# A message-passing layer on one core: eight of 104 groups take their gathered rows from x ahead of the pass

## The chip, the core and the metric

One NeuronCore of a Trainium2 chip runs the whole kernel. The metric is the device time of one execution in microseconds, lower is better. Engines by their names in the profile: PE (TensorE), DVE (VectorE), ACT (ScalarE), POOL (GpSimd) and SP (SyncE, which here only issues DMAs). PEld is PE's loading of weights. Every engine works through its own instructions in order and waits on semaphores that others raise.

## The reference

6250 nodes with 256 features, 106250 edges sorted by destination. Cut to what matters:

```python
h = relu(layernorm(x))                                  # 6250 x 256
xf = layernorm(h @ ntm_w.T + ntm_b, norm_g, norm_b)     # 6250 x 128
cat = concatenate((xf[src], xf[dst], rbf @ rtm_w.T + rtm_b))
m = gelu(layernorm(cat @ l1_w.T + l1_b, ln_g, ln_b)) @ l2_w.T + l2_b
out = x + segment_sum(m, dst) @ mtn_w.T
```

The product with `l1_w` falls into three blocks, so that `xf[src]` and `xf[dst]` enter as rows of two tables over the nodes: P (for the source) and Q (for the destination).

## The kernel before

**The head (0 to 95 us)** makes P and Q. Nodes go in 13 chunks of 512 through a pipeline of 18 steps (`over_steps`, L837): DVE takes mean and variance of the rows of x (L1036 to L1051), ACT scales and applies relu (L931 to L946), PE transposes (L888 to L900), multiplies by `ntm_w` (L884), ACT copies the result twice, once squared (L971, L973), PE multiplies by both blocks of `l1_w` and sums the squares over features (L910 to L920), and ACT and DVE scale P and Q, which SP stores to DRAM (L1138). All of x stays in SBUF in `x_s`. POOL clears the accumulator `acc` (L1190) and then waits until P is stored.

**The pass** walks over the edges in order: 832 tiles of 128 edges, eight tiles to a group, two groups to a pair, 52 pairs (`over_pairs`, L343: eight pairs written out, a loop over 42, two written out). Groups 2p and 2p+1 (h = 0 and 1) make pair p. The destinations of a group lie in a window of 80 nodes. For pair p:

- POOL (`pass_gpsimd`, L394) issues one indirect DMA per tile: 128 rows of P, 512 bytes each, into `gath`. It may run four groups ahead: it waits for the z add of group g-4 (L402). SP (`pass_sync`, L357) loads the indices of the next pair (L354), edge features and the window's rows of Q (L364, L366), loads a unit of x (L293) and stores a unit of the result (L299).
- DVE (`pair`, L522) adds the gathered rows to the product in PSUM, half a group at a time (z, L465), makes the one-hot matrix of destinations of group 2p+2+h (L424), works out the inverse standard deviation in 12 small steps (`rstd_step`, L470), adds the sums of the pair before to `acc` (L440 for counts times `l2_b`, L447 for messages), normalises h = 0 (`normalise`, L495, the steps of h = 1 between its operations), then h = 1, and last adds a unit of x to its result (`add_x_unit`, L322, the out_u line L330).
- ACT (`pair`, L603) squares z with a sum per tile (L589), copies the sums of the pair before (L577), copies the transposed one-hot of group 2p+2+h (L569), copies a unit of `acc` (L309), and applies gelu (L600).
- PE (`pair`, L679) transposes the one-hot of group 2p+2 (L642), makes the messages of the pair before (L676), then the product for group 2p+2 (L654: Q rows and edge features by the transposed one-hot, called the first product below); transposes and product for 2p+3 (the second product); the result of a unit (L319); and the sums over edges of group 2p and 2p+1 (L667), each tile's beside a count matmul with a matrix of ones (L669).

So the order of each engine's work is written out by hand, and the next pair's products are made a pair ahead. If the windows should not hold (they do for these inputs), further passes would run; they cost nothing here.

Of the kernel before, what the change touches and what calls it, by code (L numbers as in the profile page):

```python
# [31 lines left out]
P = 128  # L32
# [5 lines left out]
CT = 4  # L38
# [7 lines left out]

LAG_STATS, LAG_RELU, LAG_TRANSPOSE, LAG_Y, LAG_PQ, LAG_SCALE = range(6)
STEPS = CHUNKS + LAG_SCALE
HEAD_STEPS = LAG_SCALE + 1
LOOP_STEPS = (FULL_CHUNKS - HEAD_STEPS) // 2 * 2  # L50

# [10 lines left out]
HEAD_PAIRS, TAIL_PAIRS = 8, 2  # L62
# [11 lines left out]
assert UNITS == PAIRS  # L74
assert NODES + WIN <= TABLE_ROWS and WINDOWS * WIN <= TABLE_ROWS
# [4 lines left out]
N_CONSTS = 5  # L80
# [6 lines left out]
def bass_gnn_layer(nc, x, src, dst, rbf_t, ntm_w, ntm_b, rtm_w, rtm_b, norm_g, norm_b,  # L87
                   l1_w, l1_b, ln_g, ln_b, l2_w, l2_b, mtn_w, out):
    with ExitStack() as ctx:
# [6 lines left out]
        def sem(name):  # L96
# [11 lines left out]
        ones_bf = sb("ones_bf", [P, P], BF16)  # L108
        iota_s = sb("iota_s", [P, WIN])
        ntm_s = sb("ntm_s", [FEAT, HID])  # L110
        l1_s = sb("l1_s", [FEAT, 3 * FEAT])
        rtm_s = sb("rtm_s", [FEAT, P])
        l2_s = sb("l2_s", [FEAT, FEAT])
        mtn_s = sb("mtn_s", [P, 2, FEAT])
        cols = sb("cols", [P, 8])
        lng_b = sb("lng_b", [P, FEAT])
        lnb_b = sb("lnb_b", [P, FEAT])
        ntm_t = sb("ntm_t", [P, 2, FEAT])
        l1_t = sb("l1_t", [P, 3, FEAT])
        ab_t = sb("ab_t", [P, 2 * FEAT])  # L120
        vec_rep = sb("vec_rep", [P, 3, P])
# [6 lines left out]
        x_s = sb("x_s", [P, NODE_TILES, HID])  # L128
# [5 lines left out]
        pq_s = sb("pq_s", [P, 2, CT, 2 * FEAT])  # L134


        src_s = sb("src_s", [P, 2, 2 * GT], I32)
        dst_i = sb("dst_i", [P, EDGE_TILES], I32)
# [16 lines left out]
        ssum = sb("ssum", [P, 2, 2 * GT])  # L155
        nt = sb("nt", [P, 3, 2 * GT])
# [3 lines left out]
        out_u = sb("out_u", [UNIT, 4, HID])  # L160

# [11 lines left out]
        res_ps = oht_ps[:, 512:512 + HID]  # L173
        ht_ps = oht_ps[:, :].rearrange("p (k n) -> p k n", k=2)
        y_ps = agg_ps[:, 0, :]
        ss_ps = agg_ps[:, 1, :]
        win_ps = agg_ps[:, 0, 0:6 * WIN].rearrange("p (s n) -> p s n", s=2)
# [25 lines left out]
        x_in = [sem("x_in0"), sem("x_in1")]  # L203
# [37 lines left out]
        agg_added = sem("agg_added")  # L241
        pass_sems = [s_ready, oht_ready, oht_copied, *src_in, *rbf_in, *q_in, pre_ready,
                     gather_turn, sum_ready, ssum_ready, nt_step, norm_step, z_ready, gelu_ready, agg_ready,
                     sums_copied, msg_ready, agg_added]
# [56 lines left out]
        def copy_acc_unit(act, u, slot, again):  # L301

            if not again:
                act.wait_ge(agg_added, 4 * (min(u + 2, PAIRS) if isinstance(u, int) else u + 2))
# [38 lines left out]
        def over_pairs(eng, pair):  # L343

            for p in range(HEAD_PAIRS):
                pair(p, p % 2, p == 0, p >= 2, False)
# [10 lines left out]
        def pass_sync(sp, results=False):  # L357
# [28 lines left out]
            over_pairs(sp, pair)  # L386
# [7 lines left out]
        def pass_gpsimd(pool, results=False):  # L394

            def pair(p, par, first, warm, last):
                pool.wait_ge(src_in[par], slot_loaded(p, par))
                for h in range(2):
                    g = 2 * p + h

# [4 lines left out]
                    for t in range(GT):  # L405
                        if last and g * GT + t >= REAL_TILES:
# [4 lines left out]
                                ap=src_s[:, par, h * GT + t:h * GT + t + 1].bitcast(U32), axis=0),  # L411
                        ).then_inc(gathered[par][h][t // (GT // 2)], 16)
            over_pairs(pool, pair)

        def msg_ps(h):
            return win_ps[:, h, 2 * WIN:3 * WIN]

        def pass_vector(dve, results=False):
# [14 lines left out]
            def add_count_term(g, h, start):  # L433
# [3 lines left out]
                if not (isinstance(g, int) and g == 0):  # L437
                    dve.wait_ge(agg_added, 2 * g)
                window = acc[:, bass.ds(start, WIN)]
                nc.vector.scalar_tensor_tensor(window, win_ps[:, h, WIN:2 * WIN], cols[:, 5:6], window,  # L440
                                               ALU.mult, ALU.add).then_inc(agg_added, 1)

            def add_messages(g, h, start):

                dve.wait_ge(agg_added, 2 * g + 1)
                window = acc[:, bass.ds(start, WIN)]
                nc.vector.tensor_tensor(window, window, msg_ps(h), ALU.add).then_inc(agg_added, 1)  # L447

            def add_sums(g, h):
                start = window_start(g)  # L450
                add_count_term(g, h, start)
                add_messages(g, h, start)

            def add_gathered(p, par, h, warm):
# [4 lines left out]
                if warm:  # L459
                    dve.wait_ge(gelu_ready, 2 * g - 6)  # L460
                for a in range(2):
                    t = slice(a * HALF, (a + 1) * HALF)
                    unread = EDGE_TILES - REAL_TILES if isinstance(p, int) and (p, h, a) == (PAIRS - 1, 1, 1) else 0
                    dve.wait_ge(gathered[par][h][a], HALF * slot_loaded(p, par) - 16 * unread)
# [5 lines left out]
            def rstd_step(p, par, h, n):  # L470
# [3 lines left out]
                tiles = slice(h * GT, (h + 1) * GT)  # L474
                var, y, t = nt[:, 0, tiles], nt[:, 1, tiles], nt[:, 2, tiles]
                if n == 0:
                    dve.wait_ge(ssum_ready, 2 * p + h + 1)
                    ins = nc.vector.tensor_scalar(var, ssum[:, par, tiles], 1.0 / FEAT, EPS, ALU.mult, ALU.add)  # L478
# [16 lines left out]
            def normalise(p, par, h, beside_rstd):  # L495
# [4 lines left out]
                for a in range(2):  # L500
                    for t in range(a * HALF, (a + 1) * HALF):
                        if beside_rstd:
# [3 lines left out]
                            z[:, par, h, t, :], z[:, par, h, t, :], nt[:, 1, h * GT + t:h * GT + t + 1],  # L506
# [14 lines left out]

            def pair(p, par, first, warm, last):  # L522
                if last:

                    for h in range(2):
                        add_gathered(p, par, h, warm)
                        if h == 1:
                            for before in range(2):
                                add_sums(2 * p - 2 + before, before)
                        for n in range(NT_STEPS):  # L530
# [25 lines left out]
            over_pairs(dve, pair)  # L556
# [6 lines left out]
        def pass_scalar(act, results=False):  # L563
            def copy_one_hot(g, h, reused):
# [762 lines left out]
```

## Time and profile before

| | us |
|---|---|
| median of three runs (1166.85 to 1167.31) | 1167.3 |
| the profiled execution | 1167.64 |
| its span, first to last instruction | 1165.7 |
| busy in the span: PE, DVE, ACT, POOL | 914.1, 854.2, 582.0, 794.0 |

The span is what the profile sees; about 1.9 us of an execution lie around it. Engines overlap, so busy times don't add up to the span, and PE's busy time counts matmuls whose modelled ends overlap. The mean TensorE clock granted was 0.734 of 2.4 GHz; it has two levels, 0.5 and 1.0.

### The profile page before, as it was taken

How to read it: one execution, taken by the hardware profiler on the slowest of the kernel's cores; microseconds unless marked ns; L12 is line 12 of the kernel's file. 1: busy time of each engine (PE TensorE's matmuls, PEld its weight loads, DVE VectorE, ACT ScalarE, POOL GpSimd, SP SyncE). 2: the span in 40 equal slices, each digit the busy share in tenths (PEclk: the TensorE clock that was granted, in tenths of full speed). 3: DMA queues.
4: the chain of work that ended last, by engine and by line, in shares of the span. 5: the costliest groups of instructions: out<-in, count | busy, mean ns of one | idle time of the engine just before them, and what ended most of it. 6: DMA issues, size and time to landing. Idle time of an engine off the chain costs nothing.

```text
span 1165.7 us, 24271 instructions
## 1 busy us (share of the span) xinstructions
PE 914.1 (78%) x5779; PEld 829.7 (71%) x5779; DVE 854.2 (73%) x3155; ACT 582.0 (50%) x2288; POOL 794.0 (68%) x847
## 2 busy tenths in 40 slices
PE   5994788787878788777788788878887778878784
PEld 4784787777867677676677687777776777767673
DVE  6763777868686868777786868686877768686864
ACT  4883454454545454545445454545454454545442
POOL 3005777777777777777777777777777777777760
PEclk9996666777687867868766767676767777686755
DMA  7333222232232323232223223232323232232320
GB/s 245 107 91 101 77 69 86 80 88 82 82 85 74 93 72 95 73 87 81 87 79 83 84 78 89 72 94 73 93 74 92 74 89 79 81 86 73 92 75 18
DMA packets 84257, 100.08 MB, mean 86 GB/s; under 512 B 26948, under 2 KB 67464, under 8 KB 84216
## 3 DMA queue, kind: packets, MB, share of 16 engines
q0 software_dynamic: 26592, 54.51, 17.1%
q1 hardware_dynamic: 56472, 44.98, 12.9%
q10 hardware_dynamic: 1152, 0.13, 0.1%
q8 instruction: 14, 0.23, 0.1%
q14 instruction: 27, 0.22, 0.1%
HBM read 86.68 MB, written 12.88 MB: 85 GB/s over the span
## 4 chain that ended last, share of the span: by engine, by line
DVE 31%; POOL 28%; issue 22%; DMA 9%; PE 6%; DVEq 3%; ACT 0%; POOLq 0%; SPq 0%; ACTq 0%
POOL gath L408 28%; DVE z L505 10%; DMA gath<-p_table,src_s 8%; DVE nt L488 3%; DVE nt L490 3%; DVE nt L492 3%; DVE z L465 3%; PE agg_ps L885 2%; DVEq L431 2%; DVE z L514 2%; PE pre_ps L912 1%; DVE nt L485 1%; DVE nt L478 1%; DVE onehot L424 1%; DVE acc L440 1%
## 5 line engine op out<-in xcount | busy, mean ns | idle before, releaser
L408 POOL DMA_INDIRECT gath<-p_table,src_s x831 | 784.4, 944 | 338.3 <-issue 239.5
L667 PE MATMUL agg_ps<-onehot,gel 128*128 128x80 f32 x1664 | 366.3, 364 | 114.3 <-ACT gel L600 106.4
L667 PEld LDWEIGHTS agg_ps<-onehot,gel 128*128 128x128 f32 x1664 | 336.4, 252 | 151.7 <-ACT gel L600 125.5
L654 PE MATMUL pre_ps<-win_q,edge_t 128*128 128x128 f32 x1664 | 310.1, 362 | 89.4 <-ACT edge_t L569 84.3
L654 PEld LDWEIGHTS pre_ps<-win_q,edge_t 128*128 128x128 f32 x1664 | 286.6, 268 | 109.3 <-issue 90.0
L465 DVE TENSOR_TENSOR z<-pre_ps,gath 128x512 f32<-128x512 f32 x208 | 138.5, 686 | 239.7 <-DMA gath<-p_table,src_s 232.4
L600 ACT ACTIVATE gel<-z 128x512 f32<-128x512 f32 x208 | 130.9, 630 | 348.1 <-DVE z L514 348.0
L589 ACT ACTIVATE gel<-z 128x128 f32<-128x128 f32 x832 | 245.0, 296 | 103.8 <-DVE z L465 103.6
L505 DVE SCALAR_TENSOR_TENSOR z<-z,nt,agg_ps 128x128 f32<-128x128 f32 x832 | 255.7, 340 | 1.9
L669 PE MATMUL agg_ps<-onehot,ones_bf 128*128 128x80 bf16 x832 | 194.5, 234 | 0.0
L589 ACT ACTIVATION_READ_ACCUMULATOR gel<-z 128x1 f32 x832 | 155.7, 187 | 0.0
L669 PEld LDWEIGHTS agg_ps<-onehot,ones_bf 128*128 128x128 bf16 x832 | 150.6, 181 | 0.0
L514 DVE TENSOR_TENSOR z<-z,agg_ps 128x512 f32<-128x512 f32 x208 | 142.8, 687 | 3.6
L569 ACT ACTIVATE edge_t<-oht_ps 80x1024 f32<-80x1024 bf16 x104 | 106.0, 1020 | 73.2 <-PE oht_ps L642 72.4
L642 PE MATMUL oht_ps<-ident_bf,onehot 128*80 128x128 bf16 x832 | 97.8, 288 | 16.5 <-DVE onehot L424 16.0
L642 PEld LDWEIGHTS oht_ps<-ident_bf,onehot 128*80 128x80 bf16 x832 | 85.7, 170 | 22.4 <-DVE onehot L424 16.1
L424 DVE TENSOR_TENSOR onehot<-agg_ps,rel 128x640 f32<-128x640 f32 x104 | 84.5, 813 | 0.0
L676 PE MATMUL agg_ps<-win_sum,ml_t 128*128 128x80 f32 x208 | 56.4, 426 | 4.5 <-ACT win_sum L577 4.4
L492 DVE SCALAR_TENSOR_TENSOR nt<-nt 128x8 f32<-128x8 f32 x312 | 52.6, 169 | 5.5
L676 PEld LDWEIGHTS agg_ps<-win_sum,ml_t 128*128 128x128 f32 x208 | 49.2, 325 | 7.6 <-ACT win_sum L577 7.6
L488 DVE TENSOR_TENSOR nt<-nt 128x8 f32<-128x8 f32 x312 | 50.5, 162 | 3.7
L490 DVE SCALAR_TENSOR_TENSOR nt<-nt 128x8 f32<-128x8 f32 x312 | 50.2, 161 | 4.0 <-DVE nt L488 0.3
(99 smaller groups left out, 528.2 us busy)
## 6 DMA issues: line engine op xcount, KB each, us to landing
edge_t<-in_rbf_t SPq DMA_DIRECT2D x104, 128.0 KB
gath<-p_table,src_s POOLq DMA_INDIRECT x831, 2.5
x_u<-in_x SPq DMA_DIRECT2D x51, 121.0 KB
out<-out_u SPq DMA_DIRECT2D x51, 121.0 KB
x_s<-in_x SPq DMA_DIRECT2D x12, 512.0 KB, 4.0
win_q<-q_table SPq DMA_DIRECT2D x104, 40.0 KB
p_table<-pq_s SPq DMA_DIRECT2D x12, 256.0 KB, 2.3
q_table<-pq_s SPq DMA_DIRECT2D x12, 256.0 KB, 2.8
```

The lines of the kernel that those rows point to most:

```text
L408: pool.indirect_dma_start(out=gath[:, par, h, t, :], out_offset=None, in_=p_table, in_offset=bass.IndirectOffsetOnAxis(ap=src_s[:, par, h ...
L465: nc.vector.tensor_tensor(z[:, par, h, t, :], pre_ps[:, h, :].rearrange("p (t f) -> p t f", t=GT)[:, t, :], gath[:, par, h, t, :], ALU.add ...
L505: ins = nc.vector.scalar_tensor_tensor(z[:, par, h, t, :], z[:, par, h, t, :], nt[:, 1, h * GT + t:h * GT + t + 1], lng_ps, ALU.mult, ALU. ...
L514: nc.vector.tensor_tensor(z[:, par, h, t, :], z[:, par, h, t, :], lnb_ps.unsqueeze(1).to_broadcast([P, HALF, FEAT]), ALU.add).then_inc(z_r ...
L569: nc.scalar.activation(edge_t[0:WIN, h, :], oht_bf[0:WIN, :], ACT.Copy)\
L589: ins = nc.scalar.activation(gel[:, h, t, :], z[:, par, h, t, :], ACT.Square, accum_out=ssum[:, par, h * GT + t:h * GT + t + 1])
L600: nc.scalar.activation(gel[:, h, t, :], z[:, par, h, t, :], ACT.Gelu)\
L642: ins = nc.tensor.transpose(oht_bf[0:WIN, t * P:(t + 1) * P], bf16_view(slot, t), ident_bf[:, :])
L654: ins = nc.tensor.matmul(pre_ps[:, h, t * FEAT:(t + 1) * FEAT], edge_t[:, h, t * P:(t + 1) * P], win_q[:, h, :], start=True, stop=True)
L667: nc.tensor.matmul(win_ps[:, h, 0:WIN], gel[:, h, t, :], onehot[:, slot, t, :], start=(t == 0 and h == 0), stop=(t == GT - 1), skip_group_ ...
L669: ins = nc.tensor.matmul(win_ps[:, h, WIN:2 * WIN], ones_bf[:, :], bf16_view(slot, t), start=False, stop=(t == GT - 1), skip_group_check=True)
L676: nc.tensor.matmul(msg_ps(h), l2_t, win_sum[:, h, :], start=True, stop=True, skip_group_check=True)\
```

## The change

1. **Virtual groups.** For the eight groups g = 12k + 16 the rows of x (1024 bytes each) are gathered instead of rows of P. POOL issues these 64 gathers in the head, after its constants; clearing `acc` moves to DVE's start. In the pass POOL leaves these groups out. Their P is worked out beside the pass, two tiles at a time, in parts named T (four transposes on PE, a copy of 512 columns on ACT), Y (four matmul passes of 256 columns, two copies on ACT) and P (matmuls with one block of `l1_w` and with a column of ones, two copies on ACT). A pair holds up to two parts: on PE one between the products (place 0, ahead of the transposes for 2p+3) and one between the sums (place 1); ACT reads them ahead of its second one-hot copy and at the pair's end. DVE takes the statistics of two tiles at the end of four pairs in six, and ACT does two relus ahead of its gelus in four pairs in six. The inverse standard deviations share the 12 small steps of pairs 6k and 6k+1, over 16 columns instead of 8. The z add of a virtual group is eight operations of 128 columns.
2. **The x add moves.** DVE's `add_x_unit` stands between the two normalisations, not behind them, since parts and results share a PSUM bank.
3. **Counts.** The count matmuls go. ACT sums the columns as it copies the transposed one-hot; DVE multiplies the identity by that column; a second matmul in `messages` adds the counts times `l2_b`. DVE's count term goes.
4. **x in a ring** of four chunks; SP's load of chunk c waits for the relu of chunk c-4, and SP's table stores stand between these loads. Weights used only in the head share memory with tiles of the pass.
5. **Written out.** The pass that makes the results and the head's steps have no loops. All source indices come in one load, so that SP no longer loads indices by pairs or waits for gathers.

The diff, cut to its core:

```diff
 # pass_sync, pair
-                if not last:
+                if not results and not last:
 # pass_gpsimd, pair
-                pool.wait_ge(src_in[par], slot_loaded(p, par))
+                if not results:
+                    pool.wait_ge(src_in[par], slot_loaded(p, par))
...
+                    if results and g in VIRTUAL:
+                        continue
 # add_gathered
+                if results and g in VIRTUAL:
+                    k = VIRTUAL.index(g)
+                    dve.wait_ge(v_copied, 8 * k + 8)
+                    dve.wait_ge(nt_step, NT_STEPS * (12 * k + 15))
+                    for t in range(GT):
+                        ins = nc.vector.scalar_tensor_tensor(
+                            z[:, par, h, t, :], x_v[:, k * GT + t, 0:FEAT], nt[:, 1, GT + t:GT + t + 1],
+                            pre_ps[:, h, t * FEAT:(t + 1) * FEAT], ALU.mult, ALU.add)
 # DVE, pair
-                        (add_messages if part else add_count_term)(2 * p - 2 + h, h, starts[h])
+                        if part:
+                            add_messages(2 * p - 2 + h, h, starts[h])
+                for h in range(2):
+                    count_diagonal(2 * p + h, h, 2 * par + h)
+                if results and p % 6 == 0 and p // 6 < len(VIRTUAL):
+                    keep_root(p)
                 normalise(p, par, 0, True)
-                normalise(p, par, 1, False)
                 if results and later(p, UNIT_LAG):
                     add_x_unit(dve, p - UNIT_LAG, 1 - par, 0)
+                normalise(p, par, 1, False)
+                if results and p % 6 >= 2 and p // 6 + 1 < len(VIRTUAL):
+                    stats(p // 6 + 1, range(2 * (p % 6 - 2), 2 * (p % 6 - 1)))
 # copy_one_hot
-                nc.scalar.activation(edge_t[0:WIN, h, :], oht_bf[0:WIN, :], ACT.Copy)\
+                nc.scalar.activation(edge_t[0:WIN, h, :], oht_bf[0:WIN, :], ACT.Copy,
+                                     accum_out=counts[:, slot:slot + 1])\
 # ACT, pair
+                    if results and h == 1:
+                        read_part(p, 0)
...
+                if results and p in RELU_PAIRS:
+                    relu(RELU_PAIRS[p])
                 if not last:
                     for h in range(2):
                         gelu(p, par, h)
+                if results:
+                    read_part(p, 1)
 # sums
-                    ins = nc.tensor.matmul(win_ps[:, h, WIN:2 * WIN], ones_bf[:, :], bf16_view(slot, t),
-                                           start=False, stop=(t == GT - 1), skip_group_check=True)
 # messages
+                pe.wait_ge(diag_ready, g + 1)
+                nc.tensor.matmul(msg_ps(h), l2_t, win_sum[:, h, :], start=(h == 0), stop=False, skip_group_check=True)
+                nc.tensor.matmul(msg_ps(h), l2b_b[:, :], diag[:, h, :], start=False, stop=True, skip_group_check=True)\
                   .then_inc(msg_ready, 1)
 # PE, pair
                 for h in range(2):
+                    if results and h == 1:
+                        part(p, 0)
                     if not last:
                         transposes(2 * p + 2 + h, (2 * par + h + 2) % 4)
...
                 if results and not last and later(p, UNIT_LAG):
+                    parts_read(p)
                     result_unit(pe, p - UNIT_LAG, 1 - par, 0)
                 for h in range(2):
                     sums(2 * p + h, h, 2 * par + h, not first)
+                    if results and h == 0:
+                        part(p, 1)
 # SP, head
-                    if c >= 2:
-                        sp.wait_ge(x_in[c % 2], 16 * (c // 2))
+                    if c >= X_RING:
+                        sp.wait_ge(h_ready, c - X_RING + 1)
...
+                for c in range(X_RING, CHUNKS):
+                    load_x(c)
+                    if c >= X_RING + 3:
+                        store(c - X_RING - 3)
 # POOL, head
-                nc.gpsimd.memset(acc[:, :], 0.0).then_inc(acc_zero, 1)
+                pool.wait_ge(v_src_in, 16)
+                for k, g in enumerate(VIRTUAL):
+                    for t in range(GT):
+                        pool.indirect_dma_start(
+                            out=x_v[:, k * GT + t, :], out_offset=None, in_=x,
+                            in_offset=bass.IndirectOffsetOnAxis(
+                                ap=src_v[:, k, t:t + 1].bitcast(U32), axis=0),
+                        ).then_inc(x_v_in[k], 16)
+                pool.wait_ge(all_src_in, 16)
 # DVE, head
+                nc.vector.memset(acc[:, :], 0.0).then_inc(acc_zero, 1)
```

## Rows read from the trace of the kernel before

**Rows 1.** The page, chain that ended last: shares of the span by line.
```profile
POOL gath L408 28%; DVE z L505 10%; DMA gath<-p_table,src_s 8%; DVE nt L488 3%; DVE nt L490 3%; DVE nt L492 3%; DVE z L465 3%; PE agg_ps L885 2%; DVEq L431 2%; DVE z L514 2%; PE pre_ps L912 1%; DVE nt L485 1%; DVE nt L478 1%; DVE onehot L424 1%; DVE acc L440 1%
```

**Rows 2.** POOL by line: busy us, mean ns, idle before and what ended it.
```profile
L408 POOL DMA_INDIRECT gath<-p_table,src_s x831 | 784.4, 944 | 338.3 <-issue 239.5 <-DMA p_table<-pq_s 85.3 <-DVE z L465 13.4
```

**Rows 3.** Timeline, POOL, first and last gather: start us, us, what, [idle before].
```profile
95.76 1.11 POOL L408 DMA_INDIRECT gath<-p_table,src_s  x1 [85.31 <-DMA p_table<-pq_s]
...
1132.14 0.94 POOL L408 DMA_INDIRECT gath<-p_table,src_s  x1 [0.30 <-issue]
```

**Rows 4.** Timeline, DVE, one pair of the steady pass.
```profile
709.35 1.29 DVE L465 TENSOR_TENSOR z<-pre_ps,gath 128x512 f32<-128x512 f32 x2
...
716.35 0.69 DVE L465 TENSOR_TENSOR z<-pre_ps,gath 128x512 f32<-128x512 f32 x1 [4.18 <-DMA gath<-p_table,src_s]
...
725.39 1.12 DVE L505 SCALAR_TENSOR_TENSOR z<-z,nt,agg_ps 128x128 f32<-128x128 f32 x4
...
728.91 0.41 DVE L330 TENSOR_TENSOR out_u<-oht_ps,x_u 121x256 f32<-121x256 f32 x1
729.24 1.28 DVE L465 TENSOR_TENSOR z<-pre_ps,gath 128x512 f32<-128x512 f32 x2
```

**Rows 5.** Timeline, PE, within the sums: a count matmul and its successor.
```profile
709.11 0.27 PE L669 MATMUL agg_ps<-onehot,ones_bf 128*128 128x80 bf16 x1
709.18 0.69 PE L667 MATMUL agg_ps<-onehot,gel 128*128 128x80 f32 x2
```

**Rows 6.** Timeline, ACT, the same pair.
```profile
710.08 0.31 ACT L589 ACTIVATE gel<-z 128x128 f32<-128x128 f32 x1 [0.39 <-DVE z L465]
...
712.14 0.29 ACT L589 ACTIVATE gel<-z 128x128 f32<-128x128 f32 x1
...
712.86 0.36 ACT L577 ACTIVATE win_sum<-agg_ps 128x80 f32<-128x80 f32 x2 [0.34 <-PE agg_ps L669]
...
729.02 0.63 ACT L600 ACTIVATE gel<-z 128x512 f32<-128x512 f32 x1 [1.06 <-DVE z L514]
```

**Rows 7.** Timeline, PE, the same pair: messages, products, transposes, result.
```profile
713.39 1.09 PE L676 MATMUL agg_ps<-win_sum,ml_t 128*128 128x80 f32 x4
715.07 3.78 PE L654 MATMUL pre_ps<-win_q,edge_t 128*128 128x128 f32 x16 [0.59 <-ACT edge_t L569]
718.64 1.06 PE L642 MATMUL oht_ps<-ident_bf,onehot 128*80 128x128 bf16 x8
720.96 2.05 PE L654 MATMUL pre_ps<-win_q,edge_t 128*128 128x128 f32 x16 [1.26 <-ACT edge_t L569]
722.85 0.59 PE L319 MATMUL oht_ps<-ml_t,acc_u 128*121 128x256 f32 x2
```

**Rows 8.** Windows: busy (count) by engine, PEclk, DMA share, GB/s; last row L654 alone.
```profile
709.35:715.07 5.72, 5.13 (x31) 4.92 (x31) 2.71 (x5) 4.50 (x23) 4.31 (x5) 0.50 0.20 57
715.07:718.64 3.57, 3.57 (x17) 3.55 (x17) 2.16 (x7) 2.11 (x14) 2.83 (x3) 0.50 0.27 56
718.64:723.44 4.80, 3.54 (x27) 2.90 (x25) 4.55 (x26) 1.61 (x3) 3.60 (x4) 0.88 0.50 143
...
690.00:890.00 200.00, 59.49 (x320) 54.85 (x320) 0.70 0.29 83
```

**Rows 9.** Timeline, PE, one step of the head.
```profile
41.34 1.98 PE L885 MATMUL agg_ps<-z,ntm_t 128*128 128x512 f32 x4 [0.16 <-DVE z L1060]
43.15 1.04 PE L897 MATMUL oht_ps<-ident,z 128*128 128x128 f32 x8
44.03 1.95 PE L912 MATMUL pre_ps<-ab_t,gath 128*128 128x128 f32 x16
45.81 0.95 PE L918 MATMUL agg_ps<-ones,gath 128*128 128x1 f32 x8
```

**Rows 10.** Timeline, start of the kernel: clearing of acc, first statistics.
```profile
5.02 5.42 POOL L1190 MEMSET acc<- 128x6400 f32 x1
6.15 1.40 DVE L1041 BATCH_NORM_STATS2 bn<-x_s 128x6 f32<-128x256 f32 x4 [5.28 <-DMA x_s<-in_x]
```

More of the change, by code:

```diff
@@ L74 @@
 assert UNITS == PAIRS
+VIRTUAL = [12 * k + 16 for k in range(8)]
+PARTS = 4 * len(VIRTUAL)
+PART_PLACES = [("T", 0, 0, 1), ("Y", 0, 1, 0), ("P", 0, 1, 1), ("T", 1, 2, 0), ("Y", 1, 2, 1), ("P", 1, 3, 0),
+               ("T", 2, 3, 1), ("Y", 2, 4, 0), ("P", 2, 4, 1), ("T", 3, 5, 0), ("Y", 3, 5, 1), ("P", 3, 6, 0)]
+PLACES = {(6 * k + p, place): (work, 4 * k + i) for k in range(len(VIRTUAL)) for work, i, p, place in PART_PLACES}
+RELU_PAIRS = {6 * k + p: 4 * k + i for k in range(len(VIRTUAL)) for i, p in enumerate((0, 1, 2, 4))}
 assert NODES + WIN <= TABLE_ROWS and WINDOWS * WIN <= TABLE_ROWS
@@ L201, in bass_gnn_layer @@
         zero_out = sem("zero_out")
-        x_in = [sem("x_in0"), sem("x_in1")]
+        x_in = [sem(f"x_in{s}") for s in range(X_RING)]
         bn_step = sem("bn_step")
@@ L341, in over_units, with gathered_by, parts_done, over_pairs @@
                 unit(u, u % 2)
-        def over_pairs(eng, pair):
+        def gathered_by(g, results):
+            if not results:
+                return HALF * slot_loaded(g // 2, g // 2 % 2)
+            return 16 * HALF * sum(n not in VIRTUAL for n in range(g % 4, g + 1, 4))
+        def parts_done(p, place):
+            done = [w for (q, at), (w, i) in PLACES.items() if (q, at) < (p, place)]
+            return [done.count(w) for w in "TYP"]
+        def over_pairs(eng, pair, unrolled):
+            if unrolled:
+                for p in range(PAIRS):
+                    pair(p, p % 2, p == 0, p >= 2, p == PAIRS - 1)
+                return
             for p in range(HEAD_PAIRS):
@@ L385, in pass_sync @@
                 sources(sp, 0, 0)
[L386 removed]
+            over_pairs(sp, pair, results)
             if results:
@@ L529, in pair @@
                                 add_sums(2 * p - 2 + before, before)
+                            for now in range(2):
+                                count_diagonal(2 * p + now, now, 2 * par + now)
                         for n in range(NT_STEPS):
@@ L675, in messages, with part @@
                 pe.wait_ge(sums_copied, g + 2 - h)
-                nc.tensor.matmul(msg_ps(h), l2_t, win_sum[:, h, :], start=True, stop=True, skip_group_check=True)\
+                pe.wait_ge(diag_ready, g + 1)
+                nc.tensor.matmul(msg_ps(h), l2_t, win_sum[:, h, :], start=(h == 0), stop=False, skip_group_check=True)
+                nc.tensor.matmul(msg_ps(h), l2b_b[:, :], diag[:, h, :], start=False, stop=True, skip_group_check=True)\
                   .then_inc(msg_ready, 1)
+            def part(p, place):
+                if (p, place) not in PLACES:
+                    return
+                work, i = PLACES[p, place]
+                if p >= UNIT_LAG:
+                    pe.wait_ge(fin_ready[0], p - UNIT_LAG + place)
+                if work == "T":
+                    pe.wait_ge(v_relu, i + 1)
+                    if i > 0:
+                        pe.wait_ge(v_copied, 2 * i)
+                    for half in range(2):
+                        for t in range(2):
+                            ins = nc.tensor.transpose(v_ps[:, (2 * half + t) * P:(2 * half + t + 1) * P],
+                                                      h_v[:, t, half * P:(half + 1) * P], ident[:, :])
+                    ins.then_inc(v_turned, 1)
+                elif work == "Y":
+                    pe.wait_ge(v_ht, i + 1)
+                    for half in range(2):
+                        ins = nc.tensor.matmul(v_ps[:, 0:2 * P], ntm_t[:, half, :], ht_v[:, half, :],
+                                               start=(half == 0), stop=(half == 1))
+                    ins.then_inc(v_y, 1)
+                else:
+                    pe.wait_ge(v_yc, 2 * i + 2)
+                    for t in range(2):
+                        nc.tensor.matmul(v_ps[:, t * FEAT:(t + 1) * FEAT], yc_v[:, t * P:(t + 1) * P],
+                                         ab_t[:, 0:FEAT], start=True, stop=True)
+                    for t in range(2):
+                        ins = nc.tensor.matmul(v_ps[:, 2 * FEAT + t:2 * FEAT + t + 1], ysq_v[:, t * P:(t + 1) * P],
+                                               ones[:, 0:1], start=True, stop=True)
+                    ins.then_inc(v_p, 1)
@@ L837, in over_steps @@
         def over_steps(eng, step):
-            for k in range(HEAD_STEPS):
-                step(k, k % 2)
-            with eng.Fori(0, LOOP_STEPS // 2) as i:
-                for j in range(2):
-                    step(2 * i + (HEAD_STEPS + j), (HEAD_STEPS + j) % 2)
-            for k in range(HEAD_STEPS + LOOP_STEPS, STEPS):
+            for k in range(STEPS):
                 step(k, k % 2)
@@ L1136, in _, with store @@
                              acc[0:pad_rows // 3, 0:3 * FEAT]).then_inc(zero_out, 16)
-                def store(c, slot, tiles, rows):
+                def store(c):
+                    rows = P if c < FULL_CHUNKS else LAST_ROWS
                     for k, (table, scaled, done) in enumerate(((p_table, p_scaled, p_out),
```

252 lines of the change are left out of this document (183 added, 69 removed).

## The prediction, made before the change ran

> **What bounds the kernel now.** I read the chain that ended last first: POOL's gather line has the largest single share, and the rest is spread over many lines of DVE [rows 1]. The table of POOL's groups then shows why: 831 gathers, and of the idle time before them 85.3 us is the wait for the P table, 239.5 us lies between one gather and the next, and only 13.4 us stands against a buffer that DVE had to free [rows 2]. POOL never rests: first gather at 95.76, last at 1132.14 [rows 3], so (1132.14 - 95.76) / 830 = 1.2487 us each, 16 per pair = 19.98 us a pair, in the written-out pairs and in the looped ones alike. In DVE's timeline of one pair (first z add 709.35, next pair's 729.24, called T and T') the only wait is 4.18 us for the last gather [rows 4]. DVE needs 15.7 of the 19.9 us. So POOL paces the pass, by some 4 us a pair over DVE's own work.
>
> **What the change removes.** 64 gathers leave the pass: 64 x 1.2487 = 79.9 us of POOL. Six pairs then hold 88 gathers, 109.9 us, or 18.3 us a pair. That is worth 79.9 us only if everything else can run at 18.3 us, and the question of this prediction is whether it can.
>
> The count matmuls leave PE. They look dear in the profile, but a count matmul starts 0.07 us before the next pair of sums passes does [rows 5]: 16 of them free 1.1 us a pair. DVE's count term becomes a multiplication of the identity by a column, over the same 80 columns: nothing, between a tenth less and a tenth more, since DVE will wait further on in the pair and that wait covers either. The accumulator read on ACT's copy of a one-hot I put at 0.1 us, between nothing and the 0.29 of a whole square with its own read [rows 6]. PE gets a second matmul per message.
>
> **The ring.** The change moves the add of x (the out_u line) ahead of the second normalisation on DVE. It waits for the result matmul of the same pair, which stands on PE behind both products, and now behind a part of the virtual groups' work as well. Behind it on DVE wait the normalisation, the new statistics, and the next pair's z add, which releases ACT's squares, and these the products again. This closes a ring through DVE, ACT and PE that no gather can shorten. Step by step:
> - Result done to T': 0.10 to DVE, 0.33 for the add (728.91 to 729.24), 3.52 for the normalisation (725.39 to 728.91) [rows 4]: 3.95.
> - T to the messages: squares begin 0.73 after T and end at 712.43, the copy of the sums takes 0.36 and PE follows 0.17 later [rows 4, 6]: 3.08 + 0.53 = 3.61. Today that copy waits 0.34 for PE's last sums [rows 6]; without the counts they end before the squares do.
> - Messages: 1.09 for four passes today [rows 7], eight after: 2.0.
> - First product: 715.07 to 718.64, 3.57 [rows 7]. The clock granted there is 0.50, its lower level (1.2 GHz), and it was 0.50 in all of the 5.7 us before, with PE busy for 5.13 of them [rows 8]. The second product, at 0.88 in its stretch, takes 1.89 (720.96 to 722.85). Products cost 59.49 us in ten pairs [rows 8], 5.95 each, just what one slow and one fast product give (3.78 + 2.05 by their rows), so this is the rule in all pairs. I keep it.
> - The new part between the products: four transposes, or four passes of 256 columns, or four of 128 with four of one column. Half of the head's rows [rows 9]: 0.52, 0.99 and 0.98 + 0.48 halved from 16 and 8 (0.49 + 0.48 = 0.97), mean 0.83 at the full clock, 1.65 at half. Between them: 1.2.
> - Transposes, one-hot copy, second product, result: 718.64 to 723.44, 4.80 [rows 7, 8], with the accumulator read 4.9.
>
> Sum: 3.95 + 3.61 + 2.0 + 3.57 + 1.2 + 4.9 = 19.23 us. Four pairs of six add statistics of two tiles at the end of DVE's pair: half of the head's 1.40 for four and as much again for aggregation and its waits, 1.05. In the two pairs that follow a pair without statistics ACT is still reading a part when the z add comes (a 512-column ACT pass takes 0.63 [rows 6]): 0.65. The virtual pair's eight z adds (0.28 each by the normalisation's 1.12 for four [rows 4], against 1.29 for two) end 0.95 later, of which the squares, two halves, feel about 0.6. ACT's relus of the virtual groups stand ahead of the gelus, which PE needs only behind the result matmul: nothing; with that cover gone they would cost two passes of 256 columns, about 0.8. PE's parts wait for ACT's reads and x adds of a place earlier: nothing. Six pairs: 115.4 + 4.2 + 1.3 + 0.6 = 121.5, **20.25 us a pair**. That is longer than POOL's 18.3, and longer by 0.27 than today's 19.98.
>
> **The sum.** Pairs 0 to 41: 42 x 0.27 = +11.3. Pairs 42 to 48 (parts, no statistics): 19.23 + 0.65 = 19.88, -0.7. Pairs 49 and 50 without parts: 18.0, -3.9. End: half-clock count matmuls gone from the last sums, -1.
>
> The head: POOL issues the 64 gathers of x from about 5.0 us on, where it cleared acc [rows 10], 80 us at the pass's pace, done at 85 and under the cover of the wait until 95.76. If one costs more than (95.7 - 5.0) / 64 = 1.42 us, that cover is gone. Clearing acc goes to DVE: 5.4 us as on POOL, and DVE waits for x until 6.15 [rows 10], so 0 to 1. SP issues one small load ahead of x, 0.4. In the ring each x load waits for the relu of the chunk four before, and a table store stands behind it on SP; the head's 18 steps take 95.76 / 18 = 5.3 us each, and the first load of all has landed by 6.15, so three steps cover it; I take 0 and keep 5 as the upper end. Together +1.5. SP loses the index loads and their waits for gathers, and POOL the wait for them; the single index load has the whole head. The statistics of the first virtual group stand before the first pair, where DVE waits for gathers anyway. Writing the pass out: 0, since POOL's pace is the same in both forms today.
>
> Total: 11.3 - 0.7 - 3.9 - 1 + 1.5 = +7 us on the profiled execution's 1167.6 (span 1165.7 and 1.9 around it; the median of the runs, 1167.3, is 0.3 lower): **1174 us**. A difference under 0.2% (2.3 us) can't be told from none.
>
> Ends of this case: with the second half of the messages at the full clock and the part at 0.83, 0.9 less a pair; with the part at 1.65 and the second product slow in one pair of four, 0.85 more. Times 44 pairs: 1136 to 1211.
>
> **Rival 1, the clock comes up and POOL paces (not slower).** If the first product runs at 2.4 GHz, the ring loses 1.68 there, 1.0 in the messages and 0.37 in the part: 17.2 us, under 18.3. It decides from a ring of 18.3 on, 2 us below my sum. Then the 79.9 us come, less about 6 at the end (group 100 is virtual, but in the last two pairs DVE follows by 4 us, not by 10), with the head 1.5: 1167.6 - 79.9 + 6 + 1.5 = 1095. For it: parts fill pauses of PE, and the counts' slow stretch is shorter. Against it: the clock is down today at every first product, with PE busy ahead of it. The Trainium skill (TensorE: Matmul & The Clock Gate, section Why this matters for your kernels) asks only that pauses between bursts be short for the clock to stay up, by which this ring would be fast; the trace doesn't agree, as the clock stays at 0.50 through 5.13 busy us of 5.72. Chance 0.19.
>
> **Rival 2, both.** The clock is up in half of the pairs: (20.25 + 17.2) / 2 = 18.7, 42 x -1.25 = -53, with the other terms 1111. Chance 0.13.
>
> **Rival 3, the gathers of x overshoot the head (slower).** Each row has twice the bytes. At twice the time, 2.5 us, POOL would end at 165 instead of 85 and the pass start 70 us late; at 1.6 us 12 late; it decides at 1.42. With the ring: 1186 to 1244. Against it: the time of a gather is that of POOL's instruction for 128 rows, and their number stays. The Trainium skill (GPSIMD Engine Reference, section Key points) says that GpSimd shares its SBUF interfaces with VectorE and contends with some of its instructions; by that the gathers beside DVE's work of the head could be slower, but POOL's pace of 1.2487 beside a busy DVE shows nothing of it. Chance 0.08.
>
> **How the numbers follow.** The ring at 20.25 has the remaining 0.60. About a fifth of it lies below 1165 and 0.05 of the whole within 0.2%. Faster: 0.19 + 0.13 + 0.12 = 0.44; same 0.05; slower 0.51. The range takes in rival 1 and goes up to 1206, leaving out rival 3's far part, the ring's last few us and what is below 1090. The ring's own range is 1136 to 1211.
>
> **What would show it.** Right: pairs 20 us apart from the start, DVE waiting 3 to 4 us a pair at the add of x for the result matmul, first products of 3.5 us under 0.50, POOL waiting for z adds instead of issuing without a pause, x gathers done before 90 us. Wrong: POOL at 1.25 us without a gap, DVE waiting for gathers except after a virtual group, first products near 1.9 us, or a pass that begins late.

## The result, and the profile after

The changed kernel takes **1101.4 us** (median of four runs, 1099.9 to 1102.1) against 1167.3 (1166.9 to 1168.1) of the kernel before in the same rounds: ratio 0.943, 95% interval 0.942 to 0.945. The forecast was 1174, so the sign was wrong. The profiled execution took 1101.5 us, its span is 1099.7.

First the chain that ended last, the line that answers to [rows 1], from the page of the changed kernel:

```profile
PE pre_ps L818 19%; DVE z L579 10%; POOL gath L463 10%; DVE z L588 5%; ACT gel L708 4%; PE agg_ps L839 4%; PE agg_ps L840 3%; DVE z L533 3%; PE agg_ps L1091 2%; PE oht_ps L356 2%; PE pre_ps L1118 2%; ACT edge_t L687 2%; DVE out_u L367 2%; DVE onehot L480 2%; PE oht_ps L862 1%
```

POOL's gathers have gone from the largest share to a tenth; PE's products stand first, and behind them lines of DVE and ACT: a chain that goes round the engines (the ring of the prediction). The groups of POOL answer to [rows 2] (busy us, mean ns, idle before and what ended it):

```profile
L463 POOL DMA_INDIRECT gath<-p_table,src_all x767 | 724.1, 944 | 246.0 <-issue 228.6 <-DMA p_table<-gel 10.4 <-DVE z L533 6.4
L1408 POOL DMA_INDIRECT x_v<-in_x,src_v x64 | 60.8, 950 | 19.4 <-issue 19.4
```

64 gathers moved to the head. The timeline of POOL answers to [rows 3]: the last gather of x, the first and the last gather of P.

```profile
84.11 0.95 POOL L1408 DMA_INDIRECT x_v<-in_x,src_v  x1 [0.30 <-issue]
95.43 0.94 POOL L463 DMA_INDIRECT gath<-p_table,src_all  x1 [10.37 <-DMA p_table<-gel]
...
1054.21 0.94 POOL L463 DMA_INDIRECT gath<-p_table,src_all  x1 [0.31 <-issue]
```

Gathers now end 78 us earlier than before, but 45.5 us of the span come after the last one, where [rows 3] leave 33.6: DVE lags behind POOL. POOL itself still issues almost without a pause, 1.252 us from one gather to the next on average, as it may run four groups ahead; that alone says nothing of who paces. The list of waits shows where DVE lags (us in total, times, longest):

```profile
DVE out_u L367 <- PE oht_ps L356: 102.0, 45, 3.6
...
DVE z L533 <- DMA gath<-p_table,src_all: 41.0, 14, 4.3
```

DVE waits at the x add for the result product, 2.3 us in nearly every pair, and for gathers only in the first third: all 14 of those waits lie before 367 us. One pair of the ring, from DVE's timeline (z add T, x add, normalisation, statistics, z add T'), then from PE's:

```profile
512.06 1.25 DVE L533 TENSOR_TENSOR z<-pre_ps,gath 128x512 f32<-128x512 f32 x2
...
525.81 0.42 DVE L367 TENSOR_TENSOR out_u<-oht_ps,x_u 121x256 f32<-121x256 f32 x1 [2.29 <-PE oht_ps L356]
...
529.66 0.74 DVE L603 BATCH_NORM_STATS2 bn_v<-x_v 128x6 f32<-128x256 f32 x2
...
530.60 1.25 DVE L533 TENSOR_TENSOR z<-pre_ps,gath 128x512 f32<-128x512 f32 x2
```

```profile
515.55 0.71 PE L839 MATMUL agg_ps<-win_sum,ml_t 128*128 128x80 f32 x2 [0.37 <-ACT win_sum L696]
...
517.34 3.48 PE L818 MATMUL pre_ps<-win_q,edge_t 128*128 128x128 f32 x16
520.65 0.61 PE L868 MATMUL oht_ps<-ab_t,yc_v 128*128 128x128 f32 x4
...
523.29 2.05 PE L818 MATMUL pre_ps<-win_q,edge_t 128*128 128x128 f32 x16 [1.20 <-ACT edge_t L687]
525.17 0.59 PE L356 MATMUL oht_ps<-ml_t,acc_u 128*121 128x256 f32 x2
```

The windows between these events, one line for each term of the ring (length, busy us of PE, PEld, DVE, ACT and POOL, granted clock, DMA share, GB/s):

```profile
512.06:515.55 3.49, 2.05 (x16) 1.67 (x16) 3.49 (x8) 3.27 (x21) 2.58 (x4) 0.72 0.19 56
515.55:517.34 1.79, 1.79 (x8) 1.79 (x9) 1.55 (x9) 1.79 (x9) 1.31 (x2) 0.50 0.19 48
517.34:520.65 3.31, 3.31 (x17) 3.31 (x17) 3.18 (x19) 1.50 (x11) 2.57 (x3) 0.53 0.22 62
520.65:521.47 0.82, 0.82 (x11) 0.82 (x9) 0.82 (x4) 0.00 (x0) 0.52 (x2) 1.00 0.02 5
521.47:525.81 4.34, 3.14 (x31) 2.93 (x30) 2.01 (x12) 2.79 (x7) 3.42 (x4) 1.00 0.35 100
525.81:530.60 4.79, 3.38 (x29) 3.02 (x28) 4.69 (x15) 1.46 (x3) 3.57 (x5) 1.00 0.47 142
```

So the ring of the forecast is there, and it closes in 18.54 us here. The pair shown is one of two kinds that alternate. In the next one the clock is low in the whole first product and in the part behind it, which has four passes of 256 columns there:

```profile
535.88:539.37 3.49, 3.49 (x17) 3.49 (x17) 3.33 (x19) 1.50 (x11) 2.58 (x4) 0.50 0.20 58
539.37:541.01 1.64, 1.64 (x6) 1.21 (x6) 1.64 (x10) 0.00 (x0) 1.24 (x2) 0.53 0.35 105
```

The pitch, from x add to x add, repeats every six pairs (17.8, 19.6, 18.3, 18.7, 18.5, 19.8), 18.78 us on average, where POOL's gathers alone would need 18.3 and where it was 19.98.

### The profile page after: what moved, and what is told of

The parts are those of the page before. It is cut to its first block, busy times and chain, and to the rows that moved or that the text cites. A ratio compares the mean times of both kernels' runs of the same rounds, so it can differ in the third digit from the quotient of the medians.

```text
span 1099.7 us, 21505 instructions
## 1 busy us (share of the span) xinstructions
PE 863.3 (79%) x5667; PEld 788.3 (72%) x5667; DVE 888.5 (81%) x3356; ACT 652.1 (59%) x2616; POOL 789.0 (72%) x845
## 4 chain that ended last, share of the span: by engine, by line
PE 39%; DVE 28%; issue 12%; POOL 10%; ACT 8%; DVEq 1%; DMA 1%; ACTq 0%; SPq 0%; POOLq 0%
PE pre_ps L818 19%; DVE z L579 10%; POOL gath L463 10%; DVE z L588 5%; ACT gel L708 4%; PE agg_ps L839 4%; PE agg_ps L840 3%; DVE z L533 3%; PE agg_ps L1091 2%; PE oht_ps L356 2%; PE pre_ps L1118 2%; ACT edge_t L687 2%; DVE out_u L367 2%; DVE onehot L480 2%; PE oht_ps L862 1%
## 5 line engine op out<-in xcount | busy, mean ns | idle before, releaser
L463 POOL DMA_INDIRECT gath<-p_table,src_all x767 | 724.1, 944 | 246.0 <-issue 228.6
L818 PE MATMUL pre_ps<-win_q,edge_t 128*128 128x128 f32 x1664 | 286.7, 344 | 70.5 <-ACT edge_t L687 68.6
L818 PEld LDWEIGHTS pre_ps<-win_q,edge_t 128*128 128x128 f32 x1664 | 270.3, 254 | 79.2 <-ACT edge_t L687 79.2
L831 PE MATMUL agg_ps<-onehot,gel 128*128 128x80 f32 x1664 | 236.5, 294 | 73.8 <-ACT gel L719 68.1
L831 PEld LDWEIGHTS agg_ps<-onehot,gel 128*128 128x128 f32 x1664 | 220.8, 207 | 97.8 <-issue 49.9
L367 DVE TENSOR_TENSOR out_u<-oht_ps,x_u 121x256 f32<-121x256 f32 (+1 forms) x52 | 22.0, 424 | 102.2 <-PE oht_ps L356 102.0
L1408 POOL DMA_INDIRECT x_v<-in_x,src_v x64 | 60.8, 950 | 19.4 <-issue 19.4
L840 PE MATMUL agg_ps<-diag,l2b_b 80*128 80x80 f32 x208 | 64.9, 415 | 0.0
L566 DVE SCALAR_TENSOR_TENSOR nt<-nt 128x8 f32<-128x8 f32 (+1 forms) x312 | 52.8, 169 | 7.2
L562 DVE TENSOR_TENSOR nt<-nt 128x8 f32<-128x8 f32 (+1 forms) x312 | 51.8, 166 | 5.5
```

The lines of the kernel that those rows point to most:

```text
L463: pool.indirect_dma_start(out=gath[:, par, h, t, :], out_offset=None, in_=p_table, in_offset=bass.IndirectOffsetOnAxis(ap=(src_all[:, g * ...
L818: ins = nc.tensor.matmul(pre_ps[:, h, t * FEAT:(t + 1) * FEAT], edge_t[:, h, t * P:(t + 1) * P], win_q[:, h, :], start=True, stop=True)
L831: ins = nc.tensor.matmul(win_ps[:, h, 0:WIN], gel[:, h, t, :], onehot[:, slot, t, :], start=(t == 0 and h == 0), stop=(t == GT - 1), skip_ ...
```

## The experiments

Theory A: the ring paces the changed kernel, POOL's gathers stand 0.48 us a pair behind it. Its main rival B: POOL still paces, and the ring is only what DVE shows while it waits. All kernels below are the changed one with the edit given. Times are medians of four runs or more, and the medians of before beside them were 1167.0 to 1169.0.

**Fewer gathers.** One gather of eight left out in each group from pair 6 on:

```diff
+                        if results and g >= LEFT_OUT and t == HALF and not last:
+                            continue
...
```

> From pair 6 on one of the eight gathers of each group is left out (its rows of z are made from rows gathered earlier, so the output is another). POOL's work falls by up to 2.5 us a pair to 15.8. Theory A, the ring paces: no more than the few gather-paced pairs gain, 1088 to 1101 us. Rival B, POOL paces: 2 x 1.25 us x 42 pairs = 105 us less, 990 to 1005 us.

Measured: 1100.3 us, with 685 gathers instead of 767. 82 gathers, 102 us of POOL's time, are worth 1 us. Rival B is out. POOL now waits where it issued before, and DVE's wait is nearly the same (waits, same columns):

```profile
DVE out_u L368 <- PE oht_ps L357: 107.0, 47, 3.5
POOL gath L467 <- DVE z L537: 87.9, 30, 8.0
```

**The ring opened at two places.** The statistics ahead of the x add:

```diff
+                if results and p % 6 >= 2 and p // 6 + 1 < len(VIRTUAL):
+                    stats(p // 6 + 1, range(2 * (p % 6 - 2), 2 * (p % 6 - 1)))
                 if results and later(p, UNIT_LAG):
                     add_x_unit(dve, p - UNIT_LAG, 1 - par, 0)
                 normalise(p, par, 1, False)
-                if results and p % 6 >= 2 and p // 6 + 1 < len(VIRTUAL):
-                    stats(p // 6 + 1, range(2 * (p % 6 - 2), 2 * (p % 6 - 1)))
```

> VectorE's statistics of x (0.94 us, in four pairs of six) stand ahead of its x add instead of behind the second normalisation, so they run in the 2.3 to 2.5 us that it waits there. Theory A, the ring VectorE-ScalarE-TensorE-VectorE paces the changed kernel (18.78 us a pair against 18.3 for POOL's gathers): the ring falls by 0.94 x 4/6 = 0.63 to 18.15 and POOL takes over, so 0.46 us less in some 45 pairs: 1078 to 1090 us. Rival B, POOL's gathers pace: no change, 1099 to 1103 us. Rival C, VectorE's sum of work paces: no change, since nothing leaves VectorE.

The x add behind the second normalisation (its two lines moved below `normalise(p, par, 1, False)`):

> The x add goes back behind the second normalisation, as it stood before. Theory A: by the rows of the changed kernel the result product ends some 14.6 us after the z add and the second normalisation some 15.2 us after it, so the wait for the product goes and nothing takes its place before 16.6 us; POOL paces at 18.3: 1078 to 1090 us. TensorE's part of place 1, which must wait for the x add, stands behind the first sums, which end at about 16.7 us, so it costs nothing. Rival B, POOL paces already: 1099 to 1103. Rival D, the part of place 1 now holds up the second sums and with them the messages of the next pair: slower than the changed kernel, 1105 to 1125 us.

Measured: 1091.9 and 1091.1 us. Both are 10 us under the changed kernel and end at nearly the same time, although the first takes 0.6 us a pair out of the ring and the second opens it. That is what a bound right behind the ring does. The waits of the first and of the second show DVE back at the gathers:

```profile
DVE z L533 <- DMA gath<-p_table,src_all: 94.5, 36, 5.2
...
DVE out_u L367 <- PE oht_ps L356: 35.7, 31, 2.7
```

```profile
DVE z L533 <- DMA gath<-p_table,src_all: 113.4, 44, 4.4
...
PEld oht_ps L856 <- DVE out_u L367: 29.6, 15, 2.6
```

The expectation was 1078 to 1090, and 1 to 2 us too low. The gathers end at 1052 instead of 1054, no more can come from them; the rest of the 10 us is DVE's lag behind the last gather, 37.9 and 37.4 us instead of 45.5. The pitch is 18.3 in both, POOL's 18.3. Rival D is visible in the last line but covered.

**TensorE kept busy.** Twelve products that nothing reads, where PE waits:

```diff
+            def idle_products(n, at, start):
+                for _ in range(n):
+                    nc.tensor.matmul(at, ident[:, :], ident[:, :], start=start, stop=start, skip_group_check=True)
...
+                    if results and h == 1 and t in (0, HALF,):
+                        idle_products(4, agg_ps[:, 0, 3 * P:4 * P], False)
...
+                    if results and h == 0 and not last:
+                        if not first:
+                            pe.wait_ge(oht_copied, 2 * p + 2)
+                            idle_products(4, oht_ps[:, 0:P], True)
```

> Twelve products of 128 columns that nothing reads are put where TensorE waits: four ahead of each half of the second group's sums, four ahead of the next transposes. Theory A with the clock as a term: the first product starts at full clock and takes 1.9 us instead of 3.2 to 3.5, the ring falls to some 17.4, POOL paces: 1078 to 1090 us with a mean granted clock over 0.9. Rival E, the clock does not rise, or the products outlast the waits: the ring grows by what exceeds them, up to 12 x 0.13 to 0.25 us: 1101 to 1170 us. Rival B, POOL paces: 1099 to 1103 whatever the clock does.

Measured: 1089.6 us (1089.0 to 1093.3) at a mean clock of 0.932 (0.803 in the changed kernel). More work on PE, 12 us less time. Timeline of PE, messages and first product:

```profile
525.95 0.45 PE L845 MATMUL agg_ps<-win_sum,ml_t 128*128 128x80 f32 x2 [0.81 <-ACT win_sum L696]
...
526.95 2.05 PE L822 MATMUL pre_ps<-win_q,edge_t 128*128 128x128 f32 x16
528.84 1.03 PE L868 MATMUL oht_ps<-ht_v,ntm_t 128*128 128x256 f32 x4
```

The first product takes 1.89 us, not 3.31, the messages 1.00, not 1.79. POOL paces here too, so the gain stops at the same place (waits):

```profile
DVE z L533 <- DMA gath<-p_table,src_all: 126.9, 45, 5.1
```

**Each term by itself, with POOL out of the way.** The gathers left out again, and with them one edit at a time.

> One gather of eight left out of each group from pair 6 on, so that POOL covers nothing, and the statistics ahead of the x add. It prices the statistics in the ring by themselves. Theory A: 0.94 us in four pairs of six, 0.63 a pair, 42 pairs: 1100 - 26 = 1070 to 1078 us. If the waits take it back: 1090 to 1100.

> The same gathers left out, and the twelve unread products, the statistics left where they are. It prices TensorE's clock in the ring: the first product falls from 3.2 on average to 1.9 us and the messages by some 0.6. Theory A: 1.3 to 1.9 us a pair over 42 pairs: 1020 to 1046 us, with VectorE's own 16.4 us a pair (1004 us) as the floor. If the clock is no term of the ring: 1095 to 1103.

Measured: 1075.3 us, 25.0 less than with the gathers alone; the statistics are a term of the ring at the size of their rows. And 998.8 us with the products, 101.5 less: of the two, the clock is by far the larger. The time is below the expectation's 1020, as the pitch falls from 18.75 to 16.3, to DVE's own work (windows of that kernel, columns as above; then POOL's groups):

```profile
400.00:500.00 100.00, 87.57 (x763) 83.80 (x764) 95.73 (x363) 70.90 (x296) 75.62 (x81) 1.00 0.33 90
```

```profile
L467 POOL DMA_INDIRECT gath<-p_table,src_all x685 | 646.6, 944 | 222.0 <-issue 204.9 <-DMA p_table<-gel 11.2 <-DVE z L537 5.0
```

DVE is busy for 95.7 of 100 us. POOL, which needs 77 gathers for six pairs here, 16.0 us a pair, is close behind: it waits 5.0 us for DVE in all. So this run gives the least that the clock is worth; how short the ring itself would get it can't show. All three edits together:

> Three edits together: the statistics ahead of the x add, the twelve unread products, and one gather of eight left out of each group from pair 6 on. Theory A, ring and gathers at nearly the same pace (18.8 and 18.3): only with both out of the way does the time fall much, to the next bound, VectorE with 15.6 us of work and the gaps between its instructions, about 16 to 17 us a pair: 1000 to 1035 us, where the gathers alone gave 1100 and the ring alone 1090 to 1092. If something else paces at about 18 us (ScalarE, SP's loads, landings): 1075 to 1090 us.

Measured: 1003.9 us, inside the expectation, but 5 us more than without the statistics ahead. A likely reason is that, where DVE has no wait left, an order that puts them ahead of the normalisation only delays ACT and PE; that was not tried by itself.

**A longer ring.** Twelve products ahead of the result product:

```diff
...
+                    for _ in range(12):
+                        nc.tensor.matmul(res_ps[:, 0:P], ident[:, :], ident[:, :], start=True, stop=True)
                     result_unit(pe, p - UNIT_LAG, 1 - par, 0)
```

> Twelve unread products of 128 columns stand directly ahead of the result product, at full clock some 12 x 0.12 = 1.4 us, in the ring. It asks what the forecast's ring of 20.25 us a pair would have given. Theory A: the ring grows from 18.78 to about 20.2 and paces in all pairs, 1.4 x 46 = 65 us: 1155 to 1175 us, the forecast's 1174. If there is slack of up to 0.5 us between ring and gathers: 1140 to 1155. Rival B, POOL paces: 1101.

Measured: 1213.9 us, above all of them. The expectation mis-sized the edit: each product stands as two matmuls in the trace, and the twelve take 2.68 us (502.39 to 505.07, timeline of PE), not 1.4:

```profile
502.39 2.84 PE L901 MATMUL oht_ps<-ident 128*128 128x128 f32 x24
505.07 0.59 PE L356 MATMUL oht_ps<-ml_t,acc_u 128*121 128x256 f32 x2
```

The pitch between the x adds 6 and 42 grew by 2.30 us (18.74 to 21.04) and the time by 112.5: 49 us for each us of the ring. By that slope, an estimate, the forecast's 20.25 would have cost 1.51 x 49 = 74 us, 1175 us.

**The other parts of the change.** The 64 gathers of P put back, all else kept:

```diff
...
-                    if results and g in VIRTUAL:
-                        continue
...
+                    for a in range(2):
+                        dve.wait_ge(gathered[par][h][a], gathered_by(g, True))
```

> The changed kernel with the 64 gathers of P put back: POOL gathers the rows of the eight groups too, VectorE waits for them, and then doesn't read them. Everything else of the change stays. If the gathers left out are the whole gain (theory A: before, POOL's 16 gathers at 1.25 us set 19.98 us a pair, and the ring at 18.8 hides under it): 1163 to 1172 us. If the counts, the written-out pass or the order gain by themselves: 1101 us plus less than 64 x 1.25 = 80 us, below 1155. If the work beside the pass costs by itself: above 1175.

Measured: 1166.7 us, 0.998 (0.997 to 0.999) of before. The ring hides under POOL's 19.98 again (DVE waits 202.0 us for gathers and 4.5 for the result product), and the gathers left out are the gain. While POOL paces, everything else together is worth about 2 us. Sixteen products as large as the counts put back into the sums:

```diff
+                    if results:
+                        nc.tensor.matmul(agg_ps[:, 0, 3 * P:3 * P + WIN], ident_bf[:, :], bf16_view(slot, t),
+                                         start=False, stop=False, skip_group_check=True)
                     ins = nc.tensor.matmul(win_ps[:, h, 0:WIN], gel[:, h, t, :], onehot[:, slot, t, :],
```

> Sixteen products of 80 bfloat16 columns a pair stand between the sums again, as the counts did before; nobody reads them. Theory A with the sums partly in the ring (the messages wait for the copy of the sums): the sums of a group last some 0.55 us longer, of which 0.4 to 1 us of waiting covers most: 0 to 0.3 us a pair, 1100 to 1116 us. Rival F, the columns raise TensorE's clock ahead of the first product: the ring gets shorter by up to 1.4 us and POOL paces: 1088 to 1097 us with a higher mean clock. Rival G, the sums are wholly in the ring: 1.1 us a pair, 1140 to 1155 us.

Measured: 1096.3 us (1094.5 to 1097.2), mean clock 0.857: rival F. Work that PE does for nothing makes the changed kernel 5 us faster, since the ring has the clock in it: over 36 pairs (x adds 6 to 42) the messages take 1.43 us on average (1.00 to 1.79) instead of 1.78, and the first product 3.22 instead of 3.32. DVE's wait at the x add falls from 102.0 to 67.4 us. By this run, taking the counts off PE cost part of what the gathers gave.

**Do the gains add?** Two edits at a time, all gathers kept:

> The statistics ahead of the x add and the twelve unread products, all gathers kept; the output is the reference's. Theory A: POOL paces already with either edit, so the two do not add: 1086 to 1091 us, not 1101 - 9.5 - 11.8 = 1080. If the edits still shorten something of their own: 1078 to 1084.

> The x add behind the second normalisation, and the twelve unread products; all gathers kept, the output is the reference's. POOL paces already with either: 1086 to 1092 us. If the two still add: 1075 to 1084.

Measured: 1093.2 us (1090.6 to 1094.7), 2 us over the expectation: no more gain than either alone, as POOL bounds both (DVE waits 125.0 us for gathers, 2.6 for the result product). And 1120.8 (1115.5 to 1124.4), 30 us worse than either and outside both ranges. By its timelines it has a new ring, which was not tried by itself. PE's part now waits for the x add, and the unread products stand behind it, no longer in a wait (timeline of PE):

```profile
520.36 2.07 PE L868 MATMUL oht_ps<-ht_v,ntm_t 128*128 128x256 f32 x4 [2.47 <-DVE out_u L367]
522.23 1.91 PE L801 MATMUL agg_ps<-ident 128*128 128x128 f32 x8
523.94 1.83 PE L837 MATMUL agg_ps<-onehot,gel 128*128 128x80 f32 x8
525.56 1.36 PE L801 MATMUL agg_ps<-ident 128*128 128x128 f32 x8
```

The list of waits of that kernel shows the next step of this ring, DVE's one-hot behind PE's sums:

```profile
DVE onehot L480 <- PE agg_ps L837: 75.9, 41, 4.4
```

With all gathers, the changed kernel with the unread products (1089.6 us) and the one with the x add moved back (1091.1) can't be told apart by their runs; the second has no extra work.

## Why the prediction was wrong

The step that failed is the sum of the ring: 20.25 us a pair, measured 18.72 (mean of 34 pairs from the timelines of DVE and PE). It lay on the wrong side of before's 19.98, and the sign followed. All six terms were too long, the stretch of the second product most; the clock accounts for about a third of the error. The range held the measured time only because it took in rival 1.

| term of the ring, us | forecast | measured |
|---|---|---|
| T to the messages, with ACT's reads and the virtual z adds | 3.61 + 0.22 + 0.10 | 3.64 |
| messages | 2.0 | 1.79 |
| first product | 3.57 | 3.33 |
| part between the products | 1.2 | 0.99 |
| transposes, copy, second product, result, to DVE | 5.0 | 4.50 |
| x add, normalisation, statistics to T' | 3.85 + 0.70 | 4.47 |

- **The clock, "this is the rule in all pairs. I keep it".** It holds for the messages and for most of the first product, not behind it. That is some 0.55 of the 1.53 us, an estimate: 0.16 in the first product (3.49 in a pair wholly at 0.50, 3.33 on average) and 0.38 in the transposes (1.06 in [rows 7], 0.68 on average). The forecast carried over the 4.80 us behind the first product at 0.88 [rows 8]; in the changed kernel the clock is 1.00 there in five pairs of six (0.91 in the sixth), the transposes take 0.61 to 0.62 us in most pairs instead of 1.06, and with them the stretch 4.50 instead of 5.0. In the kernel before, too, it changed from pair to pair (4.35 to 6.57 us at 0.54 to 1.00, x adds 6 to 42). The first product takes 3.49 at 0.50 in every second pair, where 3.57 were forecast; in the others the clock rises inside it (0.53 in its first window above) and it takes 2.8 to 3.3. So rivals 1 and 2 were right in part: the clock came up, but inside or behind the first product instead of ahead of it. That rival 2's ring, 18.7, is the measured one is luck: it took messages, first product and part at the full clock in half of the pairs, and in no pair (x adds 6 to 42) did the messages or the first product run wholly at it. The Trainium skill (TensorE: Matmul & The Clock Gate, section Why this matters for your kernels) says that the clock stays up where pauses between bursts are short. The trace doesn't agree: the window of the messages above stands at 0.50, after pauses of PE of which none in that pair is over 1.2 us, and none from 200 to 1000 us over 1.5.
- **The part, 1.2** between 0.83 at the full clock and 1.65 at half: the choice of the middle was right, as the part runs at 1.00 in every second pair (0.44, 0.87, 0.81 us for the three kinds) and at 0.50 to 0.56 in the others (0.85, 1.63, 1.40). The sizes taken from the head were too large: 0.99 on average.
- **Messages 2.0**: 0.2 too much, at the low clock as assumed. **T to the messages**: 3.49 instead of 3.61 in most pairs, and with ACT's reads and the virtual z adds 0.4 us more in two positions of six, not 0.65 and 0.6. The statistics' 1.05 is not what its words give (half of 1.40 and as much again is 1.40); it was near all the same, 0.94 in the pair shown.
- **The mechanism was right.** DVE waits at the x add for the result product (2.3 us a pair, where 3 to 4 were forecast), POOL no longer sets the pace (the run with fewer gathers), and the time per us of ring is what the sum assumed: a ring of 20.25 would have given 1175 by the slope of the run with the longer ring. One sign misled: POOL at 1.25 us without a gap was to mean that the prediction is wrong in its mechanism, but with buffers for four groups and a ring 0.4 us longer than its own pace POOL hardly waits (6.4 us for z adds) and yet doesn't pace.
- **POOL's 18.3 us a pair** was right: where the ring is opened, gathers go from 95.4 to 1052 without a pause. Rival 1's 1095 is near the 1090 to 1092 of those kernels.
- **The head** was put at +1.5 us; the first gather of P starts at 95.43 instead of 95.76 [rows 3]. The gathers of x end at 85.1, as forecast (85), and rival 3 falls: 950 ns for a gather of 1024-byte rows, 944 for one of 512.
- **Counts off PE** were given 1.1 us a pair of PE, off the path, and no price for their effect on the clock. The run that puts as many products back is 5 us faster at a higher clock.
- **The pairs from 42 on** were put at 19.88 and 18.0; from pair 42 on the pitch is 18.3 and 18.7, then 16.2 to 18.3, and 22.3 into the last pair.

## What to carry to other kernels

When a change takes work from the engine that paces, write down the next ring or bound with its length and its uncertainty: here it lay 1.3 us under the old pace and 0.4 to 0.5 over POOL's new one, and an error of 8% in a sum of six terms decided the sign. Terms that carry TensorE's lower clock should be given both clocks as bounds in every stretch behind the first slow one, as the moment of its rise moves when the order of work changes. An engine that issues without a pause doesn't set the pace by that alone; taking work off it shows whether it does. And an operation that waits belongs behind work that can fill the wait: with the statistics ahead of the x add the kernel is 10 us faster than with them behind it.

## What the runs showed of the hardware that was not expected

- Matmuls that nobody reads, put into PE's waits, raise the mean granted clock from 0.803 to 0.932 and take 12 us off the kernel, or 101 us where POOL is out of the way.
- A gather of 128 rows costs POOL the same for rows of 1024 and of 512 bytes: 950 and 944 ns, 1.25 us from start to start. The Trainium skill (Perfetto Trace Analysis, section Per-instruction lifecycle: what the profiler-reported window actually captures) says that the profiled end of such a DMA is when its descriptors are written, not when the data have moved. Equal times for twice the bytes fit that.
- A float32 product of 128 columns stands as two matmuls in the trace and takes 0.22 us at the full clock (2.68 us for twelve, granted clock 1.00 in that stretch).
